# A gated cross-attention block in one program: the prologue written out per engine, and some first-batch work reordered

**Profiler page.** How to read it: one execution, slowest core, us unless ns; L and a number is a source line. 1 busy time by engine, 2 the same in 40 slices (tenths; PEclk the granted TensorE clock), 3 DMA queues, 4 the chain that set the end, 5 groups by cost and what they waited for, 6 DMA issues and landing times.

```text
span 294.5 us, 9688 instructions
## 1 busy us (share of the span) xinstructions
PE 269.0 (91%) x3269; PEld 192.4 (65%) x3269; DVE 231.8 (79%) x797; ACT 188.9 (64%) x458; POOL 174.5 (59%) x425
## 2 busy tenths in 40 slices
PE   8596889999999999999999999999999999998831
PEld 7353566767777677767776766777777767766620
DVE  5749576877979897989888897979897979986453
ACT  9633468656666676767676766666675757657510
POOL 2566544745757676758586775667676757544230
PEclk9779999999999999999999999999999999999995
DMA  7667957952545455463645444545455433500101
GB/s 225 169 182 202 226 137 221 232 142 58 134 125 152 129 148 149 111 184 106 185 113 162 126 118 127 154 113 153 130 145 149 114 101 109 138 1 3 34 1 33
DMA packets 37537, 38.59 MB, mean 131 GB/s; under 512 B 17280, under 2 KB 35056, under 8 KB 37488
## 3 DMA queue, kind: packets, MB, share of 16 engines
q1 hardware_dynamic: 37488, 37.97, 47.5%
HBM read 11.57 MB, written 1.84 MB: 46 GB/s over the span
## 4 chain that ended last, share of the span: by engine, by line
PE 59%; issue 8%; DVE 8%; DMA 6%; SPq 6%; POOL 5%; ACT 5%; POOLq 0%; ACTq 0%; DVEq 0%
PE job_ps L359 19%; PE o_ps L359 11%; PE st_ps L359 11%; PE rows_ps L359 10%; SPq L284 4%; DVE masked_scores L733 3%; PE job_ps L372 3%; DMA q_stack<-m_t 3%; DMA bo_row<-bo_in 2%; ACT p_t L566 2%; PE job_ps L400 2%; ACT k_part L581 1%; DMA x_sb<-x_in 1%; PE job_ps L421 1%; SPq L272 1%
## 5 line engine op out<-in xcount | busy, mean ns | idle before, releaser
L733 DVE CUSTOM_DVE_ANT_0 masked_scores<-rows_ps,penalty 112x375 bf16<-112x375 f32 x256 | 131.4, 544 | 30.2 <-PE rows_ps L359 29.6
L566 ACT ACTIVATE p_t<-st_ps 128x448 f32<-128x448 f32 (+1 forms) x192 | 103.5, 542 | 38.9 <-PE st_ps L359 38.4
L359 PE MATMUL rows_ps<-k_stack,q_stack 96*112 96x375 bf16 x256 | 76.3, 338 | 1.9 <-DVE row_max L733 1.5
L359 PEld LDWEIGHTS st_ps<-q_stack,k_stack 99*128 99x128 bf16 x768 | 55.6, 99 | 27.8 <-ACT p_t L566 6.7
L359 PE MATMUL st_ps<-q_stack,k_stack 99*128 99x112 bf16 x768 | 69.4, 212 | 3.3 <-DMA q_stack<-m_t 1.4
L359 PE MATMUL o_ps<-p_t,v_ones 128*17 128x112 f32 (+1 forms) x1536 | 50.2, 261 | 0.1
L359 PE MATMUL job_ps<-ctx_sb,wq_sb 128*128 128x375 f32 x128 | 48.7, 504 | 0.4 <-DVE scale_row L899 0.4
L359 PEld LDWEIGHTS rows_ps<-k_stack,q_stack 96*112 96x112 bf16 x256 | 29.0, 128 | 20.4 <-issue 9.1
L359 PEld LDWEIGHTS o_ps<-p_t,v_ones 128*17 128x17 f32 (+1 forms) x1536 | 33.4, 97 | 11.7 <-issue 6.6
L977 POOL TENSOR_TENSOR k_part<-k_rest,k_part 128x375 bf16<-128x375 f32 x32 | 28.5, 892 | 19.9 <-DVE k_part L742 16.0
L574 ACT ACTIVATE k<-job_ps,bq_sb 128x375 f32<-128x375 f32 x32 | 18.3, 573 | 28.5 <-PE job_ps L359 28.5
(11 more groups left out here) (101 smaller groups left out, 396.3 us busy)
## 6 DMA issues: line engine op xcount, KB each, us to landing
k_stack<-k_part SPq DMA_DIRECT2D x96, 192.0 KB, 2.9
ctx_sb<-ctx_t_in SPq DMA_DIRECT2D x16, 375.0 KB, 3.6
q_stack<-q_part SPq DMA_DIRECT2D x96, 56.0 KB, 2.4
mask_sb<-mask_in SPq DMA_DIRECT2D x4, 656.2 KB, 6.9
x_sb<-x_in SPq DMA_DIRECT2D x8, 224.0 KB, 3.7
out_dram<-final SPq DMA_DIRECT2D x7, 224.0 KB, 3.0
q_stack<-m_t SPq DMA_DIRECT2D x32, 5.2 KB
wq_sb<-wq_t_in SPq DMA_DIRECT2D x1, 256.0 KB, 2.7
```

The lines of the kernel that those rows point to most:

```text
L359: return nc.tensor.matmul(out_, lhs_t, rhs, start=start, stop=stop, skip_group_check=True)
L566: nc.scalar.activation(p_t[0:CHUNK[c], n % NP_, :], st_ps[n % NT][0:CHUNK[c], 0:G * S], ACT.Exp).then_inc(s_p, 1)
L733: nc.vector.tensor_tensor_reduce(out=masked_scores[:, r % NR, :], in0=rows_ps[r % NR][0:S, 0:KEYS], in1=penalty[:, b, 0:KEYS], scale=1.0, ...
```

**Old kernel.**

| | before |
|---|---|
| median of 3 executions | 298.0 us (297.63 to 298.9) |
| profiled execution | 296.33 us, span 294.5 us |
| TensorE busy | 269.0 us, 91% of the span |
| VectorE, ScalarE, GpSimd busy | 231.8, 188.9, 174.5 us |
| mean granted TensorE clock | 0.976 |

**Reference program.**

```
x = x + tanh(g_xattn) * xattn(layernorm(x), ctx, ctx)     # x 16x112x256, ctx 16x375x256
  qh, kh, vh = heads(q @ Wq.T + bq), ...                  # one Wq for all three; 16 heads of 16
  p = softmax(where(mask == 0, -1e9, qh @ kh.T / 4))      # 112 x 375 for each batch and head
  return (p @ vh) @ Wo.T + bo
x = x + tanh(g_ffn) * ffn(layernorm(x), rhs)              # rows of lhs, columns of rhs to int8
  return (int8(lhs) @ int8(rhs)) * lhs_scale * rhs_scale
```

**Modification.** The loops of ScalarE, VectorE and GpSimd start later, and what they did ahead of that is written out in an order of its own. The load of x is issued first; the loads of the gates and bo go ahead of the first mask, and the weight of the feed-forward part behind it; the mask of batch 0 is a load by itself. The projections for batch 0 follow the transpose of its queries. Three of the query transfers of batch 0 are issued by ScalarE. The first eight heads of batch 0 are scored in four units without jobs; the transfer of the maxima goes ahead of the last parts of batch 1. The transposes of the feed-forward weight and its scale row move from period -2 to period 2, and the rows of ones for batches 2 and 3 are written in periods 0 and 1. At the end, the second layer norm of the last batch goes ahead of the feed-forward scaling of the batch before it.

```diff
+    GROUPS = ((0, 1), (1, MB)) + tuple((b, b + MB) for b in range(MB, NB, MB))
...
-        FIRST_JOBS = {4: [("k0", 3)], 5: [("k1", 3)], 6: [("xt", 3)], 10: [("qp", 3)]}
-        ONCE_JOBS = {(0, 0): [("f0", 0)], (0, 8): [("f1", 0)], (1, 3): [("f2", 0)],
-                     (1, 6): [("f3", 0)], (-2, 0): [("rt", 0)], (-2, 7): [("sc", 0)]}
+        FIRST_JOBS = {4: [("xt", 3)], 5: [("k0", 3)], 6: [("qp", 3)], 7: [("k1", 3)]}
+        THIRD_JOBS = {4: [("v0", 2)], 5: [("v1", 2)], 6: [("m0", 1)], 7: [("v2", 2)], 8: [("k0", 3)],
+                      9: [("xt", 3)], 11: [("k1", 3), ("qp", 3)]}
+        SECOND_JOBS = {1: [("k0", 3)], 2: [("k1", 3)], 3: [("xt", 3)], 4: [("qp", 3)],
+                       6: [("v0", 2)], 7: [("v1", 2)], 8: [("v2", 2)]}
+        ONCE_JOBS = {(0, 0): [("f0", 0)], (0, 8): [("f1", 0)], (1, 3): [("f2", 0)], (1, 6): [("f3", 0)],
+                     (2, 0): [("rt", 0)], (2, 4): [("sc", 0)]}
         PERIODS = range(-3, NB + 2)
         START = PERIODS[0]
 
         LAST_JOBS = {3: [("ot", -1)], 4: [("nt", -1)], 5: [("wo", -1)], 7: [("q8", -2)], 8: [("ff", -2)]}
 
         def jobs_at(t, u):
-            table = FIRST_JOBS if t == START else LAST_JOBS if t == NB else JOBS
+            table = {START: FIRST_JOBS, START + 1: SECOND_JOBS, -1: THIRD_JOBS, NB: LAST_JOBS}.get(t, JOBS)
...
-        PENALTY_UNITS = ((-2, 8), (0, 5), (0, 11), (1, 3))
-        MASK_LOADS = {(-1): (1,), 0: (2, 3)}
+        PENALTY_UNITS = {(-1, 11): 1, (0, 5): 2, (0, 11): 3, (1, 3): 4}
+        MASK_LOADS = {-1: (2,), 0: (3, 4)}
...
-        WEIGHT_UNIT, ROWS_UNIT, SCALE_UNIT = (-3, 7), (-2, 1), (-2, 7)
+        ROWS_UNIT, SCALE_UNIT = (2, 0), (2, 4)
...
+        FIRST_ROW_HEADS = (2, 2, 2, 2, 1, 1, 1, 1, 1, 1, 1, 1)
...
+        def penalties_for(b):
+            return 1 + [lo <= b < hi for lo, hi in GROUPS].index(True)
+
+        def heads_in(t, u):
+            heads = FIRST_ROW_HEADS if t == -1 else ROW_HEADS
+            return range(sum(heads[:u]), sum(heads[:u + 1]))
...
+            load_x(0)
             sp.dma_start(wq_sb[:], wq_t).then_inc(s_wq, 16)
             load_ctx(0)
-            sp.dma_start(bq_sb[:], bq).then_inc(s_wq, 16)
-            load_x(0)
-            sp.dma_start(rhs_sb[:], rhs_t).then_inc(s_rhs_w, 16)
+            sp.dma_start(bq_sb[:], bq).then_inc(s_bq, 16)
             load_ctx(1)
-            load_masks(0)
             sp.dma_start(gates[:, 0:1], g_xattn.partition_broadcast(S)).then_inc(s_gates, 16)
             sp.dma_start(gates[:, 1:2], g_ffn.partition_broadcast(S)).then_inc(s_gates, 16)
             sp.dma_start(bo_row[:], bo.partition_broadcast(S)).then_inc(s_gates, 16)
+            load_masks(0)
+            sp.dma_start(rhs_sb[:], rhs_t).then_inc(s_rhs_w, 16)
+            load_masks(1)
+            fill_q(0, HI)
+            for part in (HI, MID, LO):
+                fill_k(0, part)
             for t in PERIODS:
-                if has(t + 2):
+                if has(t + 2) and t + 2 >= 1:
                     fill_k(t + 2, HI)
                     fill_q(t + 2, HI)
                 if has(t):
                     max_rows(t, 1)
-                if has(t + 2):
+                if has(t + 2) and t + 2 >= 1:
                     fill_k(t + 2, MID)
                     fill_q(t + 2, MID)
+                if t < 0 and has(t + 1):
+                    max_rows(t + 1, 0)
+                if has(t + 2) and t + 2 >= 1:
                     fill_k(t + 2, LO)
                     fill_q(t + 2, LO)
+                if t >= 0 and has(t + 1):
+                    max_rows(t + 1, 0)
+                for i in MASK_LOADS.get(t, ()):
+                    load_masks(i)
                 if 2 <= t + 4 < NB:
                     load_ctx(t + 4)
                 if t % 2 == 0 and 1 <= (t + 4) // 2 < NB // 2:
                     load_x((t + 4) // 2)
...
-            pe.wait_ge(s_wq, 32)
+            pe.wait_ge(s_wq, 16)
...
-            for j in (1, 2):
-                for half in range(2):
-                    ones_rows(j, half)
-            act.wait_ge(s_wq, 32)
+            for half in range(2):
+                ones_rows(1, half)
+            act.wait_ge(s_bq, 16)
...
+            def fill_first_q(part):
+                act.wait_ge((s_qhi, s_qmid, s_qlo)[part], 1)
+                for i in [i for i, p in enumerate(Q_PARTS) if p == part]:
+                    act.dma_start(
+                        q_stack[i:TERMS:len(Q_PARTS), 0, :, :, :].rearrange("d h a n -> d (h a n)"),
+                        q_part[:, 0, part, :, :].rearrange("p a n -> p (a n)")
+                    ).then_inc(s_qst[0], 16)
+
+            y_copy(0)
+            k_copy(0, 0)
+            k_high(0, 0)
+            q_copy(0)
+            k_copy(0, 1)
+            k_high(0, 1)
+            fill_first_q(MID)
+            fill_first_q(LO)
+            k_copy(1, 0)
+            k_high(1, 0)
+            k_copy(1, 1)
+            k_high(1, 1)
+            y_copy(1)
+            q_copy(1)
+            for c in range(KC):
+                v_copy(0, c)
+            gate()
+            v_copy(1, 0)
+            v_copy(1, 1)
+            max_copy(0, 0)
+            v_copy(1, 2)
+            k_copy(2, 0)
+            k_high(2, 0)
+            y_copy(2)
+            for t in PERIODS[3:]:
                 for u in range(UNITS):
                     n = UNITS * t + u
                     if 0 <= n < UNITS * NB:
                         exp(n)
-                    if t == 0 and u in (6, 9):
-                        ones_rows(3, 0 if u == 6 else 1)
-                    if t == START:
-                        if u == 4:
-                            k_copy(t + 3, 0)
-                            k_high(t + 3, 0)
-                        if u == 5:
-                            k_copy(t + 3, 1)
-                            k_high(t + 3, 1)
-                        if u == 6:
-                            y_copy(t + 3)
-                            gate()
-                        continue
+                    if t in (0, 1) and u in (6, 9):
+                        ones_rows(t + 2, 0 if u == 6 else 1)
+                    if t == 0 and u == 0:
+                        k_copy(2, 1)
+                        k_high(2, 1)
...
-                settle(nc.vector.tensor_scalar(row_scale[:, b % 2:b % 2 + 1], amax_n[:, :], 1.0 / INT8_MAX, None,
-                                               ALU.mult))
-                settle(nc.vector.reciprocal(inv_scale[:, :], row_scale[:, b % 2:b % 2 + 1]))
-                nc.vector.tensor_tensor(to_int[:, :], inv_scale[:, :], rstd2[:, :], ALU.mult).then_inc(s_toint, 1)
+                nc.vector.tensor_scalar(row_scale[:, b % 2:b % 2 + 1], amax_n[:, :], 1.0 / INT8_MAX, None, ALU.mult)
+                settle(nc.vector.reciprocal(inv_scale[:, :], amax_n[:, :]))
+                nc.vector.tensor_scalar(to_int[:, :], inv_scale[:, :], rstd2[:, 0:1], INT8_MAX,
+                                        ALU.mult, ALU.mult).then_inc(s_toint, 1)
...
+            x_statistics(0)
+            normalise(0)
             nc.vector.memset(k_stack[TERMS:STACK, 0, :, :, :].rearrange("p h a n -> p (h a n)").bitcast(F32), TWO_BF16_ONES
                              ).then_inc(s_ones[0], 2)
-            for t in PERIODS:
+            k_mid(0, 0)
+            q_mid(0)
+            x_statistics(1)
+            make_penalties(0)
+            k_mid(0, 1)
+            normalise(1)
+            ffn_weight_scale()
+            k_mid(1, 0)
+            ffn_weight_round()
+            k_mid(1, 1)
+            ffn_weight_int()
+            for t in PERIODS[2:]:
                 for u in range(UNITS):
-                    heads = list(heads_in(u)) if has(t + 1) else []
-                    if u == (4 if t < NB else 1) and has(t - 1):
+                    heads = list(heads_in(t, u)) if has(t + 1) else []
+                    if u == 4 and has(t - 1) and t < NB:
                         divide_by_sum(t - 1)
-                    if u == (10 if t < NB else 4) and has(t - 1):
+                    if u == 10 and has(t - 1) and t < NB:
                         gated_residual(t - 1)
                     for h in heads:
                         max_of_row(t + 1, h)
-                    if u == 1 and has(t + 3):
+                    if u == (1 if t >= 0 else 5) and has(t + 3):
                         x_statistics(t + 3)
+                    if t == -1 and u == 1:
+                        q_mid(1)
+                    if t == 0 and u == 1:
+                        k_mid(2, 0)
+                    if u == 1 and t == NB:
+                        divide_by_sum(t - 1)
                     if u == 2 and has(t - 2):
                         round_rows(t - 2)
-                    if u == 3 and has(t + 2):
+                    if u == 3 and has(t + 2) and t + 2 >= 2:
                         k_mid(t + 2, 1)
-                    if u == 4 and has(t + 2):
+                    if u == 4 and has(t + 2) and t + 2 >= 2:
                         q_mid(t + 2)
```

(70 more changed lines are left out.)

**Estimate beforehand.** TensorE was taken to bound the kernel from 44 to 265 us, chains of waits its ends. The sum -5 + 1.4 + 1.2 + 0.5 - 1, about -3 us, became -3.5 with gaps filled: 294.5 us, between 291.0 and 298.0.

**Effect.** The kernel now needs 0.81% more time.

The changed kernel takes 300.19 us (median of 7 executions, 298.79 to 301.65) against 298.11 us for the kernel before (7 executions): a ratio of 1.0081, with a 95% interval of 1.0047 to 1.0116. It is slower by about 2 us. The traced execution of the kernel before took 296.33 us, 1.8 us under its median, and that of the changed kernel 300.19 us, so the two traces lie further apart than the medians do.

A forecast was written before the change was run, and what follows sets the result against it.

The forecast's parts named there:

- the first term: Start: row scores near 19 us and first transposed scores near 28 us, from earlier query parts and maxima transfer; gain 5 us.
- The work moved into full periods: Where TensorE is full: key projection 1.4 us, feed-forward transposes and scale broadcast 1.2, rows of ones 0.5, all given back.
- The key projection after the first transposed scores: Batch 2: one key projection now follows the first transposed scores instead of preceding them; cost 1.4 us.
- The feed-forward transposes and the scale broadcast: Moved into period 2: 0.6 us and, by estimate, as much again; 1.2 us in the sum.
- The 0.5 us for the rows of ones: A second pair, 1.5 us each on ScalarE, written inside the pipeline, can hold an exponential up; perhaps 0.5 us.
- The tail: End: last batch's norm goes first; rescaled maximum about 1.3 us sooner, 0.48 us scaling returns; gain about 1 us.
- The other side: Period 0 waits for batch 1's stacks and batch 2's parts, start gain lost, moved jobs remain: 299.5 us; slower had 0.10.

**Why the prediction was wrong.**

The prediction said 294.5 us, 291 to 298, with a chance of 0.76 for faster; the kernel took 300.19 us, 0.81% slower than before.

**The main cause.** The gain at the start did not come, while the work moved out of the start is paid for later. The first row scores began at 22.50 us, 1.1 us later than before, because two waits end there almost together. TensorE, which works in order, idles 4.17 us for the layer norm of batch 1, queued on GpSimd behind batch 0's key parts. And the stacks, the query and key parts that the row scores read, land only at 21.6 to 23.3 us, as four kernels show in which TensorE was ready earlier and waited for them: the 492 KB load of the masks of batches 1 to 3 is in flight beside them until about 15.3 us, and the DMA engines are full. (The kernel before loaded these masks ahead of the stacks too, but they had landed by 11.3 us, and most of its stack transfers were issued later than that.) With the norm moved forward alone the ratio was 1.0082, with that load moved behind the stack transfers alone 1.0098, with both 0.9983 (0.9942 to 1.0025), below the intervals of the other two; the row scores then began at 21.59, 21.54 and 20.07 us. Either wait hides the other, and without both of them the slowdown is gone. The two traces with one edit alone are of the shortest executions of their kernels, so what their 0.9 us earlier row scores are worth does not show in the ratios.

**The failed step** is the first term, a gain of 5 us up to the first transposed scores, by row scores near 19 us and transposed scores near 28 us. They came at 22.50 and 33.57 us: no gain at all. (Nor is it clearly a loss: a second trace with the old start had the transposed scores at 34.39 us, where the first had 32.89, and two more with the changed start had them at 32.36 and 33.81 us.) Of the 5.6 us between 28 and 33.57 us, 3.5 are the late row scores, and 2.1 the stretch behind them, 11.1 us where 9 were expected. The prediction counted the issue of transfers, which did move forward by 2.6 us, and not their flight: the DMA engines' share between 9 and 17 us went from 0.55 to 1.02. It named the in-order jobs of batch 1 but charged them to ScalarE's copies only. The Trainium skill ("DMA: Bandwidth & Descriptors", section "Issuing engines are not separate DMA queues") says that transfers issued by several engines run on the same 16 DMA engines, so that a second issuer saves issue time only. The trace agrees: on ScalarE's queue the three query transfers took 3.3 us from issue to landing, and 2.0 us where the load of the masks had been moved behind the stacks.

**The clock** was not in the sum at all. In the idle 4.17 us the granted clock fell to half, 1.2 GHz, and it was back at full level only at 33.5 us; before, the half-level stretch in the prologue was 6.8 us, now 17.0. With TensorE kept busy by extra matmuls the stretch from row scores to transposed scores took 8.5 us in place of 11.1, so the half clock cost about 2.5 us there; that covers the 2.1 us by which the stretch missed its forecast. It is no sufficient cause: that kernel was still at 1.0136, as its row scores waited 2.05 us for the stacks and VectorE later 3.23 us for x. The Trainium skill ("TensorE: Matmul & The Clock Gate", Part 1) calls the slow level the default that activity releases. The fall in the wait agrees with it; that the clock then stayed at half, while TensorE was busy 10.63 of the 11 us from 22 to 33 us by the profile, does not. Why it stayed there was not isolated.

**The work moved into full periods** was sized about right. The key projection after the first transposed scores took 1.49 us (1.4 in the sum). The feed-forward transposes and the scale broadcast were put at 1.2 us; the transposes took 0.39 us, and the second and third output copies, between which the broadcast now stands, were 0.8 us further apart than before in every kernel with the moved work. The 0.5 us for the rows of ones was not isolated. Not foreseen was the queue order from period 0 on: x now loads behind the maxima's transfer and the masks, and TensorE waited 1.20 us in period 1. With the old order back the wait was 0.19 us and the ratio 1.0035, an interval that still overlaps the changed kernel's.

**The tail** was put at a gain of 1 us, though its own terms, 1.3 less 0.48 us, come to 0.8. The reorder alone, in the kernel before, brought the rescaled maximum 1.1 us forward and the end 0.5 us, by one trace of each. In the profiled execution of the changed kernel the clock fell ahead of the last output projection (2.02 us in place of 1.09), and the tail was 0.5 us longer: over-estimated by half, and then lost to the clock.

**The other side** that the prediction named was 299.5 us, by a period 0 that waits for batch 1's stacks and batch 2's parts. The time came near that, but by another way: in period 0 TensorE waited for neither, and the gain was lost ahead of it, before the first transposed scores.

With the early norm, the later mask load, the old load order and filled waits together, the kernel reached 0.9904 (0.9867 to 0.9940), a gain of 1.0% where 1.2% was predicted. So most of the predicted gain was there to be had, but only with four more edits on top of the change.

**What to carry to other kernels.**

When transfers on the critical path are issued earlier, look at what else the DMA engines carry at that time: a load that nobody needs soon (these masks were first read at 34.46 us), put ahead of small transfers on the critical path, costs their flight even where their issue is earlier. When two chains end together, taking one away shows nothing; take both away before calling either harmless. And in a prologue written out by hand, check each engine's order against the in-order queue of the engine that needs it next, and whether the idle time will cost that engine its clock.

**What the runs showed of the hardware.**

The half clock outlasted its occasion by far: in an idle time of 4.17 us the granted clock fell, and it stayed at 1.2 GHz for 17.0 us, although TensorE was busy 10.63 of the 11 us from 22 to 33 us by the profile. Idle waits of 3.02 and 1.92 us in the full part of the kernel, at about 60 us, were each followed by some 3 us at half clock, while the one of 1.20 us was not.

At the end the clock fell at different moments behind the same work. The tail from the last output copy to the end of the span was 13.9 to 14.0 us in six of the kernels with its reorder, and 14.9 to 15.3 us in four. TensorE's waits behind that copy were 0.7, 0.9 and 0.5 us in all of them, but the clock fell 4.7 us or more behind it in the first group, and 1.8 to 2.7 us behind it in the second.
